# First attention of a two-layer tower on one core: projections from stacked fp16 halves, scores and projections in four column tiles

## The chip, the cores and the metric

The kernel runs on one core of a Trainium2 chip, in one launch. The metric is the device time of that core in microseconds. Before the change three runs took 3121.32, 3123.66 and 3124.05 us, median 3123.66 us. Nothing is split over cores, so there are no collectives and no other core to wait for.

## What is computed

The input is 16 sequences of 1024 token ids. A convolution-like embedding gives h [16, 1024, 64]; then come an attention, a mixture of experts, a second attention and a second mixture of experts, each on a normalised h. The change is in the first attention alone:

```python
H, D = 8, 32                                  # heads, width of a head
normed = (x - mu) / jnp.sqrt(var + EPS) * ln_gamma + ln_beta
q, k, v = jnp.split(normed @ W_qkv.T, 3, axis=-1)
gate = jax.nn.sigmoid(to_heads(x @ W_gate.T + b_gate))
scores = jnp.einsum('bhid,bhjd->bhij', q, k) * D ** (-0.5)
attn = jax.nn.softmax(scores, axis=-1)
out = jnp.einsum('bhij,bhid->bhjd', attn, v) * gate     # summed over the queries i
return x + out.reshape(B, N, H * D) @ W_final.T + b_final
```

Softmax runs over j and the sum over i, so each query tile of 128 rows adds its part to all 1024 outputs.

## The kernel before, in words

**Stages.** `build` emits one after the other an identity matrix, the embedding (it also starts the loads of all weights), a layer norm, `emit_attention0`, and then the later layers. The first attention takes from about 246 to 1760 us of the profiled execution.

**Units.** Per sequence (a batch here) there are 64 units: 2 groups of 4 heads, 8 query tiles, 4 heads. TensorE computes the score of a unit, 128 queries by 1024 keys, as two matmuls of 96 rows by 128 columns into a PSUM slot (L653). The 96 rows are three stacked products of fp16 halves (high q with high k, low q with high k, high q with low k), so that the score has nearly fp32 accuracy. VectorE takes the negated row maximum (L716), ScalarE the exponential with its row sum (L766), which frees the slot. There is a ring of three such slots, used in turn by everything that a batch writes to PSUM except the attention sums.

**Sums.** Every fourth unit VectorE inverts four row sums (L723) and GpSimd multiplies v by them (`vz`, L797). From eight units behind (`LAG = 8`) TensorE adds one quarter of a query tile's sums per unit: "av", four fp32 matmuls of 128 rows by 32 columns, one per head, each in a column tile of its own (L667). An fp32 matmul is two instructions in the profile, so av is 8.

**Other items.** Projections q, k, v and gate of two groups, the transposes xT of the next batch, and the output projection (proj, two halves) are spread over the units by three tables: `OWN` (second group of this batch), `PREV` (output of the batch before), `NEXT` (first group of the next batch). A table's number is the unit after which the item stands. Each engine walks the same list of events in order, and an engine takes from it what is its own; within a unit the order is score, out, av, values, table item. q, k, v, gate, xT and proj take a ring slot each; q, k and gate are read by ScalarE, xT, v and proj by VectorE. After q or k GpSimd splits the fp32 copy in a high and a low half (`high_q`, `low_q`, L803 and L808), and SyncE's queue then stacks them with 12 DMAs of 64 KB (L621). "stage" is three GpSimd operations that normalise the next batch (L813, L815), "base" two that add bias and residual to h (L819, L821). "values" is `rz` on VectorE and `vz` on GpSimd; "out" is VectorE's gated copy of the sums (L728).

The three event lists are a batch's own; the first batch has a prologue (`prep_events`), the middle 14 are one loop, the last has no next batch. At the end of a list each engine resets its semaphores one by one (`settle`, L66).

```python
OWN = {8: ("q", 1), 12: ("k", 1), 15: ("high_q", 1), 17: ("low_q", 1), 18: ("high_k", 1), 20: ("low_k", 1),
       27: ("v", 1), 29: ("gate", 1)}
PREV = {14: ("proj", 0), 34: ("proj", 1)}
if u % HG == 2 and (u > HG or has_prev):
    events.append(Event("values", (u // HG - 1) % queries))
```

Before, q, k, v and gate are fp32 matmuls with 64 rows from xT (L681 for q, k, gate; L687 for v).

Of the kernel before, what the change touches and what calls it, by code (L numbers as in the profile page):

```python
# [29 lines left out]
P = 128  # L30
# [65 lines left out]
def attention0_weights(ctx, nc, wqkv, wgate, bgate, wfin, bfin, gamma, beta):  # L96
    w = Weights(ctx, nc, "a0")
    w.w_n = w.tensor("w_qkv", [P, 3 * HEADS * DH], (lambda t: t[LOWER, :], wqkv))
    w.w_y = w.tensor("w_gate", [P, HEADS * DH], (lambda t: t[UPPER, :], wgate))
    w.w_f = w.tensor("w_fin", [P, GROUPS, D], (whole, wfin.rearrange("(g p) o -> p g o", p=P)))  # L100
    w.b_g = w.tensor("b_gate", [P, GROUPS], (whole, bgate))
    w.b_f = w.tensor("b_fin", [P, D], (whole, bfin.partition_broadcast(P)))

    w.aff = w.tensor("aff", [P, 2], (lambda t: t[LOWER, 0:1], gamma.unsqueeze(1)),
                     (lambda t: t[LOWER, 1:2], beta.unsqueeze(1)))
    return w
# [50 lines left out]
def emit_identity(nc, ctx, ident):  # L157
    with nc.semaphore("ident_zero") as zeroed, nc.Block() as block:
        @block.gpsimd
        def _(pool):  # L160
            pool.memset(ident[:, :], 0.0).then_inc(zeroed, 1)
            pool.wait_ge(zeroed, 1)
            pool.affine_select(out=ident[:, :], in_=ident[:, :], compare_op=ALU.not_equal, fill=1.0,
                               base=0, pattern=[[-1, P]], channel_multiplier=1)
# [308 lines left out]
LAG = 8  # L473

# [9 lines left out]
NEXT = {22: ("stage", 0), 25: ("base", 0), 32: ("xT", 0), 40: ("q", 0), 43: ("high_q", 0), 44: ("low_q", 0),  # L484
# [14 lines left out]
def prep_events():  # L499
    return [Event("stage"), Event("base"), Event("xT"), Event("q"), Event("high_q"), Event("low_q"),  # L500
            Event("k"), Event("high_k"), Event("low_k"), Event("v"), Event("gate")]
# [51 lines left out]
def emit_attention0(nc, h_sb, stats, ident, w):  # L553
    mean, r1, r2 = stats[:, 0, :], stats[:, 2, :], stats[:, 3, :]
    schedule = attention_schedule()
    with ExitStack() as ctx:
        sb = lambda name, shape, dt=F32: ctx.enter_context(nc.sbuf_tensor(name, shape, dt))
        w_n, w_y, w_f, b_g, b_f, aff = w.w_n, w.w_y, w.w_f, w.b_g, w.b_f, w.aff
        xT = sb("xT", [P, T])
        split_in = [sb(f"split_in{i}", [P, T]) for i in range(2)]  # L560
# [32 lines left out]
        staged = s("staged")  # L593
        copied = s("copied")
# [15 lines left out]
        def _(sp):  # L610
            def body(b, b_next, events):
                for e in events:
                    if e.kind not in ("low_q", "low_k"):
                        continue
# [8 lines left out]
                split_done.settle(sp)  # L623
# [3 lines left out]
        def _(pe):  # L627
# [3 lines left out]
            pe.wait_ge(w_scaled.sem, w_scaled.take())  # L631

            def body(b, b_next, events):
                unread = 0
                for e in events:
                    if e.kind in READER:
# [9 lines left out]
                        unread += (READER[e.kind] == "dve") - (e.slot_reader == "dve")  # L646
                        pe.wait_ge(free.sem, free.take())
                        if e.kind == "q" and e.n == 0 and unread:
                            xT_read = slot_free["dve"]
                            pe.wait_ge(xT_read.sem, xT_read.taken + unread)  # L650
                    if e.kind == "score":
                        for j in range(2):
                            last = nc.tensor.matmul(tile[:, j * HALF:(j + 1) * HALF],  # L653
                                                    q_st[e.group][:, e.head, e.tile * P:(e.tile + 1) * P],
                                                    k_st[e.group][:, e.head, j * HALF:(j + 1) * HALF],
                                                    start=True, stop=True)
# [20 lines left out]
                    elif e.kind in ("q", "k", "gate"):  # L677
                        col = e.n * P + (HEADS * DH if e.kind == "k" else 0)
                        weight, rows = (w_y, UPPER) if e.kind == "gate" else (w_n, LOWER)
# [19 lines left out]
                for q in (w_scaled, *slot_free.values(), out_free, vz_done, staged, *stacked):  # L699
# [4 lines left out]
        def _(dve):  # L704
# [46 lines left out]
        def _(act):  # L751
# [4 lines left out]
            def body(b, b_next, events):  # L756
                for e in events:
# [15 lines left out]
                    if e.kind in ("q", "k"):  # L773
                        i = 0 if e.kind == "q" else 1
                        nc.scalar.activation(split_in[i][:, :], tile[:, :], ACT.Copy,
                                             scale=(SCALE0, 1.0)[i]).then_inc(free.sem, 1)
                        act.drain().then_inc(copied.sem, 1)
                    elif e.kind == "gate":
                        nc.scalar.activation(gate[e.n][:, :], tile[:, :], ACT.Tanh, bias=b_g[:, e.n:e.n + 1],
                                             scale=0.5).then_inc(free.sem, 1)  # L780
# [5 lines left out]
        def _(pool):  # L786
# [4 lines left out]
            def body(b, b_next, events):  # L791
                for e in events:
# [29 lines left out]
                for q in (rz_done, copied, pool_done):  # L822
# [1111 lines left out]
```

## Time and profile before

| | |
|---|---|
| median of three runs | 3123.66 us (3121.32 to 3124.05) |
| the profiled execution | 3122.59 us, its span in the trace 3120.7 us |
| TensorE busy | 2822.1 us (90%), 19862 matmul instructions |
| VectorE busy | 2142.4 us (69%) |
| ScalarE busy | 2010.7 us (64%) |
| GpSimd busy | 1099.3 us (35%) |
| mean granted TensorE clock | 0.955 of full speed; 1.00 from 320 to 1760 us |

Busy shares are of the whole span. An engine counts as busy from the start of an instruction to its modelled end, so a TensorE that waits for the pipeline to empty counts as busy too. The busy share of a stage and the idle time in front of single instructions say more than the shares of the page.

### The profile page before, as it was taken

What the parts mean: (1) busy time and instruction counts of PE and PEld (TensorE: products, weight loads), DVE (VectorE), ACT (ScalarE), POOL (GpSimd) and SP (SyncE); (2) the same over time, 40 slices, a digit from 0 to 9 for tenths busy, and PEclk for the clock granted to TensorE, in tenths of its full rate; (3) what the DMA queues carried; (4) which work ended last, traced back from release to release, by engine and by line L of the source; (5) the groups of instructions that cost most, each with busy time, mean ns of one, the idle gap of its engine ahead of it and who ended that gap; (6) DMA issues with size and microseconds to landing.
All of it is one profiled execution on the core that took longest, in us unless ns stands there. A gap on an engine that the chain in (4) does not pass through costs nothing. (4 is left out here: it accounts for less than half of the span.)

```text
span 3120.7 us, 51201 instructions
## 1 busy us (share of the span) xinstructions
PE 2822.1 (90%) x19862; PEld 1147.9 (37%) x19862; DVE 2142.4 (69%) x3042; ACT 2010.7 (64%) x2973; POOL 1099.3 (35%) x1030
## 2 busy tenths in 40 slices
PE   6885999999999999999999589999997999999375
PEld 3442233333333333333333234444443454554221
DVE  3443988888898888898888854454443555555576
ACT  2233888888888888888888656666663433433153
POOL 5542233233233223223322234444443222222276
PEclk9996999999999999999999789999997999999687
DMA  7650111111111111111111000000000000000011
GB/s 190 177 148 21 42 42 30 30 40 33 28 40 40 26 35 40 25 35 40 32 29 41 1 1 1 0 0 0 0 0 1 1 0 0 0 0 0 7 52 49
DMA packets 59961, 99.70 MB, mean 32 GB/s; under 512 B 22849, under 2 KB 24002, under 8 KB 59906
## 3 DMA queue, kind: packets, MB, share of 16 engines
q1 hardware_dynamic: 48130, 56.99, 7.2%
q0 software_dynamic: 11776, 41.97, 4.6%
q8 instruction: 35, 0.57, 0.1%
q14 instruction: 20, 0.16, 0.0%
HBM read 44.37 MB, written 4.19 MB: 16 GB/s over the span
## 5 line engine op out<-in xcount | busy, mean ns | idle before, releaser
L716 DVE TENSOR_REDUCE nmax<-ring 128x1 f32<-128x1024 f32 x1024 | 1190.0, 1213 | 121.9 <-PE ring L653 120.8
L766 ACT ACTIVATE exps<-ring,nmax 128x1024 f32<-128x1024 f32 x1024 | 1140.3, 1114 | 201.2 <-DVE nmax L716 199.8
L667 PE MATMUL outT<-exps,vz 128*32 128x256 f32 x8192 | 640.6, 391 | 1.6 <-POOL vz L797 1.1
L653 PE MATMUL ring<-k_stack,q_stack 96*128 96x512 f16 x2048 | 619.1, 387 | 20.6 <-DMA k_stack<-split_lo 13.1
L797 POOL TENSOR_TENSOR vz<-v,rz 128x128 f32<-128x128 f32 x257 | 102.6, 399 | 1038.0 <-DVE rz L723 953.0
L1037 ACT ACTIVATE hid<-hps,b 128x1024 f32<-128x1024 f32 x256 | 283.3, 1113 | 178.6 <-PE hps L964 178.5
L667 PEld LDWEIGHTS outT<-exps,vz 128*32 128x32 f32 x8192 | 169.1, 108 | 419.0 <-issue 337.4
L1430 DVE TENSOR_SCALAR a<-sps 128x1024 f32<-128x1024 f32 x128 | 156.2, 1220 | 211.9 <-PE sps L1331 210.4
L1464 ACT ACTIVATE a<-a 128x1024 f32<-128x1024 f32 x128 | 135.3, 1057 | 253.6 <-DVE a L1430 253.6
L653 PEld LDWEIGHTS ring<-k_stack,q_stack 96*128 96x128 f16 x2048 | 120.7, 98 | 457.1 <-ACT exps L766 314.4
L985 PE MATMUL yps<-hid,w 128*64 128x512 f32 x1024 | 267.1, 600 | 5.9 <-ACT hid L1037 4.2
L1342 PE MATMUL ops<-a,v 128*128 128x512 f32 x512 | 243.5, 598 | 10.1 <-ACT a L1464 9.4
L1091 POOL TENSOR_TENSOR acc<-acc,term 128x512 f32<-128x512 f32 x112 | 142.5, 1272 | 270.4 <-DVE term L1218 270.4
L964 PE MATMUL hps<-xs,w1h 128*64 128x512 f16 x1024 | 198.9, 382 | 5.2 <-issue 5.2
L964 PE MATMUL hps<-xs,w1l 128*64 128x512 f16 x1024 | 198.7, 381 | 0.0
L766 ACT ACTIVATION_READ_ACCUMULATOR exps<-ring,nmax 128x1 f32 x1024 | 197.4, 193 | 0.0
L1218 DVE SCALAR_TENSOR_TENSOR term<-yps,b,wb 128x512 f32<-128x512 f32 x112 | 84.0, 750 | 117.4 <-PE yps L985 116.4
L244 POOL DMA_INDIRECT win<-in_table,idx x128 | 121.6, 950 | 88.5 <-PE psT L262 64.5
L681 PE MATMUL ring<-xT,w_qkv 64*128 64x512 f32 x256 | 131.8, 637 | 16.3 <-ACT exps L766 14.8
L262 PE MATMUL psT<-ident,win 128*128 128x128 f32 x640 | 93.5, 288 | 54.2 <-DVE winT L365 26.8
L1307 POOL TENSOR_TENSOR a_ql<-a_q,a_qh 128x1024 f16<-128x1024 f32 x16 | 42.0, 2627 | 282.1 <-DVE a_qh L1439 282.1
L365 DVE COPY winT<-psT 128x640 f32<-128x640 f32 x64 | 52.7, 823 | 126.6 <-PE psT L262 126.6
(238 smaller groups left out, 3728.0 us busy)
## 6 DMA issues: line engine op xcount, KB each, us to landing
q_stack<-split_hi SPq DMA_DIRECT2D x256, 64.0 KB, 2.0
k_stack<-split_hi SPq DMA_DIRECT2D x256, 64.0 KB, 2.0
q_stack<-split_lo SPq DMA_DIRECT2D x128, 64.0 KB, 2.0
k_stack<-split_lo SPq DMA_DIRECT2D x128, 64.0 KB, 2.0
out_h<-h SPq DMA_DIRECT2D x16, 256.0 KB
win<-in_table,idx POOLq DMA_INDIRECT x128, 3.9
w1f<-in_m_w SPq DMA_DIRECT2D x2, 512.0 KB
w<-in_m_w SPq DMA_DIRECT2D x1, 512.0 KB
```

Source lines behind the costliest of these rows:

```text
L653: last = nc.tensor.matmul(tile[:, j * HALF:(j + 1) * HALF], q_st[e.group][:, e.head, e.tile * P:(e.tile + 1) * P], k_st[e.group][:, e.head ...
L667: last = nc.tensor.matmul(outT[h * DH:(h + 1) * DH, quarter], vz[:, e.n % EG, h * DH:(h + 1) * DH], e_sb[:, e.n % EG, h, quarter], start=f ...
L681: last = nc.tensor.matmul(tile[:, j * HALF:(j + 1) * HALF], weight[rows, col:col + P], xT[rows, j * HALF:(j + 1) * HALF], start=True, stop ...
L716: nc.vector.tensor_reduce(nmax[:, e.head:e.head + 1], ring[e.slot][:, :], axis=AX.X, op=ALU.max, negate=True).then_inc(max_done.sem, 1)
L766: nc.scalar.activation(e_sb[:, k, e.head, :], tile[:, :], ACT.Exp, bias=nmax[:, e.head:e.head + 1], scale=1.0, accum_out=zsum[:, k, e.head ...
L964: last = nc.tensor.matmul(hps[ht % 2][half, cols], w1[:, ht, half], xs[par][:, cols], start=(n == 0), stop=(n == 1), skip_group_check=True)
L985: last = nc.tensor.matmul(yps[expert % 2][half * D:(half + 1) * D, :], w2_sb[:, ht, :], hid[ht % 2][:, half * HALF:(half + 1) * HALF], sta ...
L1037: nc.scalar.activation(hid[ht % 2][:, :], hps[ht % 2][:, :], ACT.Gelu, bias=b1_sb[:, ht:ht + 1], scale=1.0 / WS).then_inc(gelu_done.sem, 1)
L1091: step(nc.gpsimd.tensor_tensor(acc[:, :], acc[:, :], term[e % 2][:, :], ALU.add))
L1342: last = nc.tensor.matmul(ops_[:, cols], v_sb[par][:, m * P:(m + 1) * P], a_sb[m % 2][:, cols], start=(m == 0), stop=(m == TILES - 1), ski ...
L1430: nc.vector.tensor_scalar(a_sb[m % 2][:, :], sps[m % 2][:, :], 0.0, S1 ** -0.5, ALU.max, ALU.mult).then_inc(relu_done.sem, 1)
L1464: nc.scalar.activation(a_sb[m % 2][:, :], a_sb[m % 2][:, :], ACT.Square).then_inc(a_ready.sem, 1)
```

## The change

The two weight tensors are loaded twice, to both halves of the partitions, scaled by 64 and split into fp16 halves in the attention's prologue. xT is split on GpSimd (`high_x`, `low_x`) and stacked by four DMAs of 64 partitions into `n_stack` and `y_stack`. q, k and gate become 16 fp16 matmuls with 32 columns each, v 16 fp16 matmuls with 128 columns, a score 8 matmuls with 32 columns. NEXT is laid out anew. q waits for the stacks in place of a wait for xT's slot. PREV and OWN stay.

```diff
 def attention0_weights(...):
-    w.w_n = w.tensor("w_qkv", [P, 3 * HEADS * DH], (lambda t: t[LOWER, :], wqkv))
-    w.w_y = w.tensor("w_gate", [P, HEADS * DH], (lambda t: t[UPPER, :], wgate))
+    w.w_n = w.tensor("w_qkv", [P, 3 * HEADS * DH], (lambda t: t[UPPER, :], wqkv),
+                     (lambda t: t[LOWER, :], wqkv))
+    w.w_y = w.tensor("w_gate", [P, HEADS * DH], (lambda t: t[UPPER, :], wgate),
+                     (lambda t: t[LOWER, :], wgate))
...
-NEXT = {22: ("stage", 0), 25: ("base", 0), 32: ("xT", 0), 40: ("q", 0), 43: ("high_q", 0), 44: ("low_q", 0),
+NEXT = {21: ("stage", 0), 23: ("base", 0), 33: ("xT", 0), 35: ("high_x", 0), 36: ("low_x", 0), 43: ("q", 0),
+        45: ("high_q", 0), 46: ("low_q", 0),
         48: ("k", 0), 50: ("high_k", 0), 51: ("low_k", 0), 56: ("v", 0), 58: ("gate", 0)}
...
 def prep_events():
-    return [Event("stage"), Event("base"), Event("xT"), Event("q"), Event("high_q"), Event("low_q"),
+    return [Event("stage"), Event("base"), Event("xT"), Event("high_x"), Event("low_x"), Event("q"), Event("high_q"), Event("low_q"),
...
+        wn_hl = [sb(f"wn_{n}", [P, 3 * HEADS * DH], F16) for n in ("hi", "lo")]
+        wy_hl = [sb(f"wy_{n}", [P, HEADS * DH], F16) for n in ("hi", "lo")]
+        n_st = sb("n_stack", [P, T], F16)
+        y_st = sb("y_stack", [P, T], F16)
...
# SyncE
+                    if e.kind == "low_x":
+                        sp.wait_ge(split_done.sem, split_done.take())
+                        for dst, part, rows in ((n_st[LOWER, :], hi[0], LOWER), (n_st[UPPER, :], lo[0], LOWER),
+                                                (y_st[UPPER, :], hi[0], UPPER), (y_st[LOWER, :], lo[0], UPPER)):
+                            sp.dma_start(dst, part[rows, :]).then_inc(x_stacked.sem, 16)
...
# TensorE
-            pe.wait_ge(w_scaled.sem, w_scaled.take())
+            pe.wait_ge(w_scaled.sem, w_scaled.take(2))
...
+                        if e.kind == "q" and e.n == 0:
+                            pe.wait_ge(x_stacked.sem, x_stacked.take(4 * 16))
...
-                        if e.kind == "q" and e.n == 0 and unread:
-                            xT_read = slot_free["dve"]
-                            pe.wait_ge(xT_read.sem, xT_read.taken + unread)
                     if e.kind == "score":
                         for j in range(2):
-                            last = nc.tensor.matmul(tile[:, j * HALF:(j + 1) * HALF],
-                                                    q_st[e.group][:, e.head, e.tile * P:(e.tile + 1) * P],
-                                                    k_st[e.group][:, e.head, j * HALF:(j + 1) * HALF],
-                                                    start=True, stop=True)
+                            for c in range(HG):
+                                rows = slice(c * DH, (c + 1) * DH)
+                                last = nc.tensor.matmul(tile[rows, j * HALF:(j + 1) * HALF],
+                                                        q_st[e.group][:, e.head, e.tile * P + c * DH:
+                                                                      e.tile * P + (c + 1) * DH],
+                                                        k_st[e.group][:, e.head, j * HALF:(j + 1) * HALF],
+                                                        start=True, stop=True)
...
# q, k, gate
-                            last = nc.tensor.matmul(tile[:, j * HALF:(j + 1) * HALF], weight[rows, col:col + P],
-                                                    xT[rows, j * HALF:(j + 1) * HALF], start=True, stop=True)
+                            cols = slice(j * HALF, (j + 1) * HALF)
+                            for n in range(2):
+                                for c in range(HG):
+                                    rows = slice(c * DH, (c + 1) * DH)
+                                    last = nc.tensor.matmul(tile[rows, cols],
+                                                            weight[n][:, col + c * DH:col + (c + 1) * DH],
+                                                            stack[:, cols], start=(n == 0), stop=(n == 1),
+                                                            skip_group_check=True)
...
# v
-                            last = nc.tensor.matmul(tile[:, t * P:(t + 1) * P], xT[D:P, t * P:(t + 1) * P],
-                                                    w_n[D:P, col:col + P], start=True, stop=True)
+                            for n in range(2):
+                                last = nc.tensor.matmul(tile[:, t * P:(t + 1) * P], n_st[:, t * P:(t + 1) * P],
+                                                        wn_hl[n][:, col:col + P], start=(n == 0), stop=(n == 1))
...
-                for q in (w_scaled, *slot_free.values(), out_free, vz_done, staged, *stacked):
+                for q in (w_scaled, *slot_free.values(), out_free, vz_done, staged, x_stacked, *stacked):
...
# VectorE
-            nc.vector.tensor_scalar(w_f[:, :, :], w_f[:, :, :], 0.5, None, ALU.mult).then_inc(w_scaled.sem, 1)
+            nc.vector.tensor_scalar(w_f[:, :, :], w_f[:, :, :], 0.5 / WSA, None, ALU.mult).then_inc(w_chain.sem, 1)
+            for full in (w_n, w_y):
+                nc.vector.tensor_scalar(full[:, :], full[:, :], WSA, None, ALU.mult).then_inc(w_chain.sem, 1)
+            dve.wait_ge(w_chain.sem, w_chain.take(3))
+            for full, (high, low) in ((w_n, wn_hl), (w_y, wy_hl)):
+                nc.vector.tensor_copy(high[:, :], full[:, :]).then_inc(w_chain.sem, 1)
+                dve.wait_ge(w_chain.sem, w_chain.take())
+                nc.vector.tensor_tensor(low[:, :], full[:, :], high[:, :], ALU.subtract).then_inc(w_scaled.sem, 1)
...
                         if e.kind == "xT":
+                            dve.drain().then_inc(xT_ready.sem, 1)
...
# GpSimd
+                    elif e.kind == "high_x":
+                        pool.wait_ge(xT_ready.sem, xT_ready.take())
+                        nc.gpsimd.tensor_tensor(hi[0][:, :], xT[:, :], one[:, :].to_broadcast([P, T]),
+                                                ALU.mult).then_inc(pool_done.sem, 1)
+                        pool.wait_ge(pool_done.sem, pool_done.take())
+                    elif e.kind == "low_x":
+                        nc.gpsimd.tensor_tensor(lo[0][:, :], xT[:, :], hi[0][:, :],
+                                                ALU.subtract).then_inc(split_done.sem, 1)
```

Besides, ScalarE's scales are divided by 64, and one more semaphore of the identity's block is reset.

## Rows read from the trace of the kernel before

**Rows 1.** Windows, one batch and six plain units: busy (x instructions) per engine, clock, DMA

```profile
1017.80:1108.80 91.00, 89.72 (x734) 29.80 (x726) 80.17 (x87) 79.02 (x134) 27.86 (x29) 1.00 0.14 35
1022.40:1029.30 6.90, 6.62 (x60) 1.51 (x57) 6.90 (x9) 6.90 (x14) 0.80 (x2) 1.00 0.00 0
```

**Rows 2.** Timeline of PE: start, us, line, tile and operands [idle before]

```profile
1032.42 1.07 PE L667 MATMUL outT<-exps,vz 128*32 128x256 f32 x16
...
1042.03 0.60 PE L653 MATMUL ring<-k_stack,q_stack 96*128 96x512 f16 x2
1042.55 0.64 PE L667 MATMUL outT<-exps,vz 128*32 128x256 f32 x8
1043.12 0.61 PE L653 MATMUL ring<-k_stack,q_stack 96*128 96x512 f16 x2
```

**Rows 3.** Timeline of PE in the first mixture of experts

```profile
1896.62 0.38 PE L964 MATMUL hps<-xs,w1l 128*64 128x512 f16 x2
1896.94 0.18 PE L953 MATMUL side<-wrh,xs 128*128 128x8 f16 x1
...
1897.33 0.17 PE L954 MATMUL side<-wrl,xs 128*128 128x8 f16 x1
...
1899.18 0.38 PE L964 MATMUL hps<-xs,w1l 128*64 128x512 f16 x2
1899.39 1.02 PE L985 MATMUL yps<-hid,w 128*64 128x512 f32 x4
```

**Rows 4.** Timeline of three engines: a freed slot, and a score's maximum

```profile
283.97 1.11 ACT L766 ACTIVATE exps<-ring,nmax 128x1024 f32<-128x1024 f32 x1 [13.58 <-DVE nmax L716]
...
285.23 0.13 PEld L653 LDWEIGHTS ring<-k_stack,q_stack 96*128 96x128 f16 x2 [1.75 <-ACT exps L766]
...
1042.69 3.48 DVE L716 TENSOR_REDUCE nmax<-ring 128x1 f32<-128x1024 f32 x3
```

**Rows 5.** Timeline of ACT: exponentials next to items

```profile
1030.61 1.11 ACT L766 ACTIVATE exps<-ring,nmax 128x1024 f32<-128x1024 f32 x1
...
1043.95 1.11 ACT L766 ACTIVATE exps<-ring,nmax 128x1024 f32<-128x1024 f32 x1 [1.73 <-DVE nmax L716]
...
1061.12 1.11 ACT L766 ACTIVATE exps<-ring,nmax 128x1024 f32<-128x1024 f32 x1 [2.21 <-DVE nmax L716]
...
1078.82 1.11 ACT L766 ACTIVATE exps<-ring,nmax 128x1024 f32<-128x1024 f32 x1
...
1092.52 1.12 ACT L766 ACTIVATE exps<-ring,nmax 128x1024 f32<-128x1024 f32 x1 [0.74 <-DVE nmax L716]
```

**Rows 6.** Timeline of POOL from unit 18 to the stage of the next batch

```profile
1047.47 0.40 POOL L797 TENSOR_TENSOR vz<-v,rz 128x128 f32<-128x128 f32 x1 [1.86 <-DVE rz L723]
...
1049.80 2.13 POOL L808 TENSOR_TENSOR split_lo<-split_in,split_hi 128x1024 f16<-128x1024 f32 x1
1052.06 0.40 POOL L797 TENSOR_TENSOR vz<-v,rz 128x128 f32<-128x128 f32 x1
...
1054.86 1.04 POOL L815 TENSOR_TENSOR split_in<-split_in,stats 128x512 f32<-128x512 f32 x1 [0.18 <-POOL split_in L813]
```

**Rows 7.** Timeline of PE: the sums of unit 24, and three items

```profile
1029.54 1.98 PE L681 MATMUL ring<-xT,w_qkv 64*128 64x512 f32 x4 [0.52 <-ACT exps L766]
...
1040.19 2.00 PE L694 MATMUL ring<-w_fin,gated 128*128 128x64 f32 x16
...
1052.60 0.64 PE L667 MATMUL outT<-exps,vz 128*32 128x256 f32 x8
...
1056.65 2.05 PE L687 MATMUL ring<-w_qkv,xT 64*128 64x128 f32 x16
```

**Rows 8.** Timeline of SP in the prologue: DMA issues

```profile
265.07 2.48 SPq L621 DMA_DIRECT2D q_stack<-split_hi  x4
```

**Rows 9.** The page's DMA issues: size, us from issue to landing

```profile
q_stack<-split_hi SPq DMA_DIRECT2D x256, 64.0 KB, 2.0
```

**Rows 10.** Windows, five us with the densest instructions on PE

```profile
1747.00:1752.00 5.00, 3.93 (x67) 1.92 (x70) 1.90 (x5) 2.89 (x6) 1.15 (x3) 1.00 0.00 0
```

More of the change, by code:

```diff
@@ L162, in _ @@
             pool.wait_ge(zeroed, 1)
+            pool.sem_inc(zeroed, -1)
             pool.affine_select(out=ident[:, :], in_=ident[:, :], compare_op=ALU.not_equal, fill=1.0,
@@ L473 @@
 LAG = 8
+WSA = 64.0
 READER = {"score": "act", "q": "act", "k": "act", "gate": "act", "xT": "dve", "v": "dve", "proj": "dve"}
@@ L593, in emit_attention0 @@
         staged = s("staged")
+        xT_ready = s("xT_ready")
+        x_stacked = s("x_stacked")
+        w_chain = s("w_chain")
         copied = s("copied")
@@ L622, in body @@
                                          part[h * DH:(h + 1) * DH, :]).then_inc(stacked[e.n].sem, 16)
-                split_done.settle(sp)
+                for q in (split_done,):
+                    q.settle(sp)
             turns(sp, body)
@@ L630, in _ @@
             w.wait(pe)
-            pe.wait_ge(w_scaled.sem, w_scaled.take())
+            pe.wait_ge(w_scaled.sem, w_scaled.take(2))
             def body(b, b_next, events):
-                unread = 0
                 for e in events:
@@ L644, in body @@
                             pe.wait_ge(out_free.sem, out_free.take())
+                        if e.kind == "q" and e.n == 0:
+                            pe.wait_ge(x_stacked.sem, x_stacked.take(4 * 16))
                         free = slot_free[e.slot_reader]
-                        unread += (READER[e.kind] == "dve") - (e.slot_reader == "dve")
                         pe.wait_ge(free.sem, free.take())
-                        if e.kind == "q" and e.n == 0 and unread:
-                            xT_read = slot_free["dve"]
-                            pe.wait_ge(xT_read.sem, xT_read.taken + unread)
                     if e.kind == "score":
                         for j in range(2):
-                            last = nc.tensor.matmul(tile[:, j * HALF:(j + 1) * HALF],
-                                                    q_st[e.group][:, e.head, e.tile * P:(e.tile + 1) * P],
-                                                    k_st[e.group][:, e.head, j * HALF:(j + 1) * HALF],
-                                                    start=True, stop=True)
+                            for c in range(HG):
[5 more added lines that the diff above has]
+                                                        start=True, stop=True)
                         last.then_inc(score_done.sem, 1)
@@ L678, in body @@
                         col = e.n * P + (HEADS * DH if e.kind == "k" else 0)
-                        weight, rows = (w_y, UPPER) if e.kind == "gate" else (w_n, LOWER)
+                        weight, stack = (wy_hl, y_st) if e.kind == "gate" else (wn_hl, n_st)
                         for j in range(2):
-                            last = nc.tensor.matmul(tile[:, j * HALF:(j + 1) * HALF], weight[rows, col:col + P],
-                                                    xT[rows, j * HALF:(j + 1) * HALF], start=True, stop=True)
+                            cols = slice(j * HALF, (j + 1) * HALF)
[6 more added lines that the diff above has]
+                                                            skip_group_check=True)
                         last.then_inc(item_done["act"].sem, 1)
@@ L709, in _ @@
             nc.vector.tensor_scalar(b_g[:, :], b_g[:, :], 0.5, None, ALU.mult).then_inc(b_scaled.sem, 1)
-            nc.vector.tensor_scalar(w_f[:, :, :], w_f[:, :, :], 0.5, None, ALU.mult).then_inc(w_scaled.sem, 1)
+            nc.vector.tensor_scalar(w_f[:, :, :], w_f[:, :, :], 0.5 / WSA, None, ALU.mult).then_inc(w_chain.sem, 1)
[6 more added lines that the diff above has]
+                nc.vector.tensor_tensor(low[:, :], full[:, :], high[:, :], ALU.subtract).then_inc(w_scaled.sem, 1)
+            w_chain.settle(dve)
             def body(b, b_next, events):
@@ L775, in body @@
                         nc.scalar.activation(split_in[i][:, :], tile[:, :], ACT.Copy,
-                                             scale=(SCALE0, 1.0)[i]).then_inc(free.sem, 1)
+                                             scale=(SCALE0 / WSA, 1.0 / WSA)[i]).then_inc(free.sem, 1)
                         act.drain().then_inc(copied.sem, 1)
@@ L779, in body @@
                         nc.scalar.activation(gate[e.n][:, :], tile[:, :], ACT.Tanh, bias=b_g[:, e.n:e.n + 1],
-                                             scale=0.5).then_inc(free.sem, 1)
+                                             scale=0.5 / WSA).then_inc(free.sem, 1)
                 for q in (b_scaled, max_done, e_free, item_done["act"]):
@@ L821, in body @@
                         nc.gpsimd.tensor_tensor(h, h, yn[:, :, 0:D], ALU.add).then_inc(staged.sem, 1)
-                for q in (rz_done, copied, pool_done):
+                for q in (rz_done, copied, xT_ready, pool_done):
                     q.settle(pool)
```

## The prediction

> **What bounds the kernel now.** The first view is the page: TensorE is busy for 90% of the span, and the change cuts TensorE's work, so it seems worth much. The second is the windows [rows 1]. In one batch of the first attention TensorE is busy for 89.72 of 91.00 us, but ScalarE for 79.02 and VectorE for 80.17, and in six plain units, with no projection near, VectorE and ScalarE are busy for all of 6.90 us. The pace there is 4.59 us for four units (one `vz` to the next, 1047.47 to 1052.06 [rows 6]), 1.15 each, and it is VectorE's: a row maximum per unit and a reciprocal per four.
>
> The third view is TensorE's timeline [rows 2]. Two score matmuls take 0.52 us and av 0.57, together 1.09. The pure streaming is less: 16 av instructions (four groups of four column tiles) take 1.07 where 8 would, by 1042.55, show 0.64, so a group adds 0.215 and a unit of four groups streams for 0.86. The rest is emptying the array where the tile shape changes from `96*128` to `128*32` and back. The mixture of experts shows the same: from a pair in `128*64` to a matmul in `128*128` 0.32 us pass (1896.62 to 1896.94), from a pair to another of the same shape, though fp16 turns fp32, 0.21 (1899.18 to 1899.39) [rows 3]. So each switch costs some 0.1.
>
> The fourth is the slot's round. An exponential that starts at 0 gives its slot back at 1.26 (283.97 to 285.23), a score that starts on TensorE lets VectorE start 0.66 later (1042.03 [rows 2] to 1042.69 [rows 4]), and its exponential starts 1.26 behind that (1043.95 [rows 5]). Round: 3.18, for three slots 1.06 a unit, below the pace of 1.15. **A plain unit gains nothing** from a faster TensorE. What can be gained is ScalarE's idle time at the items, 91.00 - 79.02 = 12.0 us a batch [rows 1].
>
> **The change, part by part.** Times are from one profiled execution of 3122.6 us, span 3120.7, 1.1 below the median of 3123.66. I follow the exponentials through a batch; "exponential 8" is unit 8's.
>
> *Scores.* Four groups of column tiles in a unit, 0.86 to 0.9 us, no switch. Hidden behind VectorE's pace; worth nothing by itself. It lets TensorE catch up after an item.
>
> *q, k, gate.* Four groups, 0.9 us for 1.98 [rows 7]. Units 8 to 15 hold q, k, proj. Before they take 1043.95 - 1030.61 = 13.34 us [rows 5]. After: exponential 9 at 2.28 (VectorE's gated copy of 1.13 lies in front of row maximum 9, then 1.26; q's copy on ScalarE, about 1.1, lies beside it); units 10 to 12, whose sums come two quarters at a time and hold TensorE for 1.3 us, 3.53; exponential 13 with k's copy in front 2.28. That copy ends 1.02 behind the end of exponential 12, at 7.96, and its slot starts proj at 8.1. From proj's start to exponential 15 it is 3.76, as before (1040.19 [rows 7] to 1043.95). Sum 11.9: **1.45 us saved**.
>
> *The stage moved from 22 to 21.* This is the dear part. GpSimd works in order. Before, the low half of unit 20 ends at 1051.93, `vz` of unit 22 runs at 1052.06 to 1052.46, and the sums of unit 24, which need it, start at 1052.60 [rows 6, 7], so there is no slack. The stage comes behind it and ends at 1055.90, 3.44 us. With the stage first, `vz` ends at 51.93 + 3.44 + 0.45 = 1055.8 and the sums start at 1055.95, 3.35 late. TensorE is in order too: score 25 waits behind them (0.45), its maximum starts 0.66 later and its exponential 1.26 later, at 1058.35. On the old pace it is 1043.95 + 10 x 1.147 = 1055.4. The ring holds nothing against that: **2.95 us lost**. What was late there before, the base behind unit 26, is early now, but v covered it.
>
> *v, twice.* 16 instructions in 2.05 us before [rows 7]. After 16 fp16 matmuls with 128 columns. Their weight loads are as in the router's 16 matmuls, which start 26 ns apart (1896.94 to 1897.33 [rows 3]); the streaming of 128 columns is a quarter of 0.21. I take 0.055 each, 0.9 in all; bounds 0.055 and 0.128, today's. The slot comes at -1.05 against exponential 27, v is ready at about 0, VectorE copies for 1.14, maximum 28 follows, exponential 28 at 2.35, where it is 3.41 now (1.2 plus the idle 2.21 [rows 5]): **1.05 saved**, twice 2.1.
>
> *gate, twice.* TensorE's part shrinks by 1.1 us, from the 1.98 of q's shape [rows 7], but ScalarE's read of 1.1 covers most of it: 0.35 saved for both, between nothing and 2.2; nearer to nothing, since ScalarE has the same read either way.
>
> *xT and proj at 33 and 34.* Their matmuls stay fp32 in `128*128`. xT's read now holds VectorE 0.1 longer for its drain. Even.
>
> *q away from "out".* Before, q stood at 40, beside VectorE's gated copy. Now the copy stands alone (2.28 for a step of 1.15, 1.1 lost), q at 43 and k at 48 cost ScalarE's copies only. Exponentials 40 to 49 take 13.7 before (1078.82 to 1092.52 [rows 5]); after 2.28 + two copies of 1.12 + eight steps of 1.14 = 13.65. Even, 0.05 saved.
>
> *New GpSimd and DMA work in the batch.* high_x and low_x, 1.9 and 2.13 us (the row of 1049.80 and the time ahead of it [rows 6]), lie in GpSimd's gap between units 34 and 38. Four issues of 0.62 follow on SyncE's queue [rows 8], then 2.0 to landing for 64 KB [rows 9], say 2.5 to 3 for 128 KB. That is at 13 us behind exponential 33; q wants the stacks at 14. Hidden, with one us to spare. SyncE's twelve DMAs for q, started later than now, end about when k's twelve (7.5 us) may begin, and k's land some 2 us before the next batch's first score. TensorE has one reset more at the loop's end: 0.1 (between nothing and an issue of 0.62).
>
> Per loop batch: -1.45 + 2.95 - 2.1 - 0.35 - 0.05 + 0.1 = **-0.9**; 14 of them -12.6. The first batch has no proj: -0.7. The last has no stage: -3.0. Together -16.3.
>
> *Prologue.* On the path between xT and q: high_x, low_x, four issues, landing: 0.1 + 1.9 + 2.1 + 2.5 + 2.6 = 9.2; q itself is 1.8 shorter, at the halved clock. **+7.4**. The weight split on VectorE (seven small operations, some 3.6 us by elements) lies beside GpSimd's stage and base, 6 us before the transposes. If it weren't hidden it would cost the 3.6. Loads twice: 256 KB in a stage of 200 us; 0 to 1.
>
> Net -9: 3113.6 on the profiled execution, **3114** in the runs.
>
> On the matmul supply a row and a rule stand apart. The densest five microseconds hold 67 matmuls [rows 10], 75 ns each; a plain unit now wants 16 in 1.15 us, 72 each. The row is no limit, since a wait lies in it. The Trainium skill (TensorE: Matmul & The Clock Gate, "Wait — 56ns, not 53.3ns?") puts an issue through the sequencer at about 62 ns per matmul where hardware decoding is off. By it, as an estimate, 16 take 0.99, still under the pace, but units with two quarters of sums or with v stretch, and some 0.6 a batch of the gain goes: no change overall.
>
> **The rivals.** *A, the stage's delay doesn't bite* (the sums of unit 24 don't wait, or the ring bridges it). For it: three slots are ahead. Against: the order of the events and the times above. 15 x 2.95 = 44 less: 3070. Chance 0.10.
> *B, slower: TensorE's supply.* 32 instructions where a plain unit had 20. It decides from 72 ns per matmul on. At 75, 16 take 1.19, 0.045 above the pace, 64 x 16 of them 46 us: 3160. For it: no row shows a denser stretch of five us. Against: 26 ns in short bursts [rows 3]. Chance 0.12.
> *C, v's weight loads aren't hidden.* At 0.1 us each v takes 1.6, 0.7 more, twice a batch: 22 us, 3136. Against: the 26 ns. Chance 0.10.
> *D, supply at a milder price.* At 72 ns plain units just hold, but the four units a batch with two quarters of sums have 24 matmuls (1.73 us for 1.3 streamed) and v's two have 32 (2.30 for 1.76). Slots bridge most of it; 0.6 a batch is left, 9 us: 3123. Chance 0.08.
> *E, column tiles of fp16 don't overlap*, 8 x 0.21 a score: hundreds of us. Pairs of fp16 and fours of fp32 do overlap [rows 2, 3]. Chance 0.02.
> The forecast has 0.58; its own range is 3100 to 3126, as each of the ten steps may be 0.1 off.
>
> **How the numbers follow.** 0.2% is 6.2 us, about what can be told from no change. Faster (below 3117.4): two thirds of the forecast's case, A and a quarter of D, 0.38 + 0.10 + 0.02 = 0.50. Slower: B, C and E, 0.24. Same: the rest of the forecast's case and of D, 0.26. The range leaves out A, E and part of B: 3092 to 3150.
>
> **What would show it.** In the changed trace: no 0.1 us gap between score and av, plain pace still 1.15, and `PEld outT <- POOL vz` with one wait of over 3 us a batch at unit 24, followed by an exponential some 3 us late. v in 0.9 us, idle in front of exponential 28 near 1.2. The first score near 289 us, not 281.6. The forecast is wrong if the plain pace moves, if unit 24 has no such wait, or if q waits for the x stacks' DMAs in the loop.

## The result and the profile after

The changed kernel takes 3218.48 us (median of four runs, 3216.73 to 3220.56) where the one before takes 3122.79 beside it: ratio 1.0307, interval 1.0289 to 1.0325, some 96 us **slower**. The forecast was 3114, the range 3092 to 3150. The span of the profiled execution is 3214.9 us, against 3120.7.

First what stood neither in the rows nor in the argument ahead. The page has a line for the queue that carries instructions; after the change:

```profile
q8 instruction: 197, 3.23, 0.4%
```

The columns are packets, megabytes, share. Before, the same line had 35 packets and 0.57 MB. One packet is 16 KB in both. From the first branch back of the first attention's loop to the last one there is no packet before; after the change there are 11 or 12 in every turn.

The second view is the source view of the loop's own line, L617 now, the branches at the end of the 14 turns. Columns: queue, instruction, count, shortest / median / longest in ns, start of the first and the last.

```profile
L617 DVEq COMPARE_BRANCH  x14: 50/56/69, 470.8 to 1753.6; - x14
L617 PEldq COMPARE_BRANCH  x14: 76/4146/4891, 471.3 to 1754.2; - x14
```

The same of the kernel before:

```profile
L605 DVEq COMPARE_BRANCH  x14: 50/56/67, 467.3 to 1662.6; - x14
L605 PEldq COMPARE_BRANCH  x14: 76/207/214, 467.5 to 1662.8; - x14
```

TensorE's branch back takes 4.1 us in place of 0.2 (its shortest, 76 ns, is the last one, which isn't taken), while VectorE's is as it was. VectorE's row also gives a turn: (1753.6 - 470.8) / 13 = 98.7 us against (1662.6 - 467.3) / 13 = 91.95. The profiled spans differ by 94.2 us: thirteen turns of 6.7 are 87.5 of it, 3.5 come before the first branch and 3.2 behind the last.

What the branch does to the engines, in TensorE's timeline:

```profile
1059.51 0.61 PE L670 MATMUL ring<-k_stack,q_stack 96*32 96x512 f16 x8
1059.96 0.61 PE L685 MATMUL outT<-exps,vz 128*32 128x256 f32 x8
1064.92 1.04 PE L670 MATMUL ring<-k_stack,q_stack 96*32 96x512 f16 x8 [4.36 <-issue]
1065.73 1.09 PE L685 MATMUL outT<-exps,vz 128*32 128x256 f32 x8
1066.58 1.09 PE L670 MATMUL ring<-k_stack,q_stack 96*32 96x512 f16 x8
1067.44 1.09 PE L685 MATMUL outT<-exps,vz 128*32 128x256 f32 x8
```

and ScalarE's:

```profile
1061.70 1.11 ACT L800 ACTIVATE exps<-ring,nmax 128x1024 f32<-128x1024 f32 x1
1062.71 0.19 ACT L800 ACTIVATION_READ_ACCUMULATOR exps<-ring,nmax 128x1 f32 x1
1067.27 1.11 ACT L800 ACTIVATE exps<-ring,nmax 128x1024 f32<-128x1024 f32 x1 [4.37 <-DVE nmax L749]
1068.29 0.19 ACT L800 ACTIVATION_READ_ACCUMULATOR exps<-ring,nmax 128x1 f32 x1
1068.98 1.11 ACT L800 ACTIVATE exps<-ring,nmax 128x1024 f32<-128x1024 f32 x1 [0.50 <-DVE nmax L749]
```

TensorE's idle time of 4.36 us is put down to "issue": it waited for nothing of another engine. Inside it one stretch has traffic of the DMA engines (the last column is GB/s):

```profile
1061.80:1063.00 1.20, 0.00 (x0) 0.00 (x0) 0.00 (x0) 1.10 (x2) 0.00 (x0) 1.00 0.07 14
```

14 GB/s for 1.20 us are 16.8 KB. It is one packet of the instruction queue, on record from 1061.91 to 1063.35; TensorE's first weight load behind it starts at 1064.89. The ring of three slots bridges none of the idle time. After it score and sums take 1.71 us a unit (1064.92 to 1066.58, 1068.29) where they take 0.87 at full speed, and ScalarE waits 0.5 at each exponential for three more units. The windows show why; columns as in [rows 1], the last but two is the granted clock:

```profile
1064.90:1071.20 6.30, 6.28 (x64) 2.94 (x68) 3.83 (x5) 2.92 (x5) 0.39 (x1) 0.52 0.02 5
1072.00:1077.00 5.00, 3.96 (x64) 1.31 (x56) 5.00 (x7) 4.62 (x9) 0.40 (x1) 1.00 0.00 0
```

0.52 is nearly all of the stretch at the lower of the clock's two levels, 1.2 GHz. TensorE had stood still for 4.4 us before it. From the exponential of 1061.70 to that of 1068.98 it is two steps, 2.3 us at the pace of 1.15; they took 7.3, and the next two steps are 0.5 too long each. So the branch with its tail costs about 6 us in this turn.

The wait that the forecast put at unit 24 is there too. GpSimd, and TensorE beside it:

```profile
1097.94 1.04 POOL L855 TENSOR_TENSOR split_in<-h,stats 128x512 f32 x1
1099.16 1.04 POOL L855 TENSOR_TENSOR split_in<-split_in,stats 128x512 f32<-128x512 f32 x1 [0.18 <-POOL split_in L855]
1100.38 1.04 POOL L857 TENSOR_TENSOR split_in<-split_in,stats 128x512 f32<-128x512 f32 x1 [0.18 <-POOL split_in L855]
1101.38 0.40 POOL L831 TENSOR_TENSOR vz<-v,rz 128x128 f32<-128x128 f32 x1
```

```profile
1098.09 0.62 PE L670 MATMUL ring<-k_stack,q_stack 96*32 96x512 f16 x8
1101.83 1.08 PE L685 MATMUL outT<-exps,vz 128*32 128x256 f32 x8 [3.13 <-POOL vz L831]
1102.69 1.08 PE L670 MATMUL ring<-k_stack,q_stack 96*32 96x512 f16 x8
```

The three operations of the stage stand in front of `vz`, the sums of unit 24 wait 3.13 us for it [rows 6, 7 have the order of before], and again the clock is at half behind the wait (1.08 where 0.61 is usual).

### The profile page after: what moved, and what is told of

It reads as the page before. It is cut to its first block and busy times, and to the rows that moved or that the text cites. A ratio compares the mean times of both kernels' runs of the same rounds, so it can differ in the third digit from the quotient of the medians.

```text
span 3214.9 us, 65976 instructions
## 1 busy us (share of the span) xinstructions
PE 2680.1 (83%) x27158; PEld 1225.9 (38%) x27158; DVE 2159.2 (67%) x3048; ACT 2003.8 (62%) x2973; POOL 1164.6 (36%) x1062
## 5 line engine op out<-in xcount | busy, mean ns | idle before, releaser
L670 PE MATMUL ring<-k_stack,q_stack 96*32 96x512 f16 x8192 | 673.5, 406 | 191.6 <-ACT exps L800 70.4
L685 PE MATMUL outT<-exps,vz 128*32 128x256 f32 x8192 | 658.7, 404 | 56.8 <-POOL vz L831 48.7
L670 PEld LDWEIGHTS ring<-k_stack,q_stack 96*32 96x32 f16 x8192 | 159.3, 99 | 613.7 <-ACT exps L800 433.6
L685 PEld LDWEIGHTS outT<-exps,vz 128*32 128x32 f32 x8192 | 262.9, 117 | 301.7 <-POOL vz L831 83.2
L247 POOL DMA_INDIRECT win<-in_table,idx x128 | 121.5, 950 | 87.5 <-PE psT L265 63.8
L837 POOL TENSOR_TENSOR split_hi<-split_in,one 128x1024 f16<-128x1024 f32 x64 | 121.1, 1892 | 54.4 <-ACTq L811 54.4
L842 POOL TENSOR_TENSOR split_lo<-split_in,split_hi 128x1024 f16<-128x1024 f32 x64 | 136.9, 2139 | 3.8
```

The source lines that it names most:

```text
L670: last = nc.tensor.matmul(tile[rows, j * HALF:(j + 1) * HALF], q_st[e.group][:, e.head, e.tile * P + c * DH: e.tile * P + (c + 1) * DH], k ...
L685: last = nc.tensor.matmul(outT[h * DH:(h + 1) * DH, quarter], vz[:, e.n % EG, h * DH:(h + 1) * DH], e_sb[:, e.n % EG, h, quarter], start=f ...
```

## The experiments

The theory is that the loop body of TensorE, 1486 recorded instructions a turn before and 2400 after, no longer stays in its instruction memory, so that each taken branch waits for a fetch. The expectations call it F. Its rivals: the branch waits for something else that the change brought, a reset more or the x stacks (Q); each instruction has a price (S); or column tiles themselves are slow (T). "Instructions" are the matmuls and weight loads recorded on TensorE in one turn; waits and resets are not among them. A turn is the distance of VectorE's branches as above.

**Scores whole again.** The changed kernel with the old score loop:

```diff
-                            for c in range(HG):
-                                last = nc.tensor.matmul(tile[rows, ...], q_st[... e.tile * P + c * DH: ...], ...)
+                            last = nc.tensor.matmul(tile[:, j * HALF:(j + 1) * HALF],
+                                                    q_st[e.group][:, e.head, e.tile * P:(e.tile + 1) * P], ...)
```

> The changed kernel with the scores as before, two matmuls of 96x128; projections stay tiled, tables stay new. TensorE's loop body goes from 2400 to some 1630 recorded instructions. Theory F (the loop body no longer stays in TensorE's instruction memory, so its loop branch waits for a fetch): the branch takes 0.2 us and not 3.4 to 4.9, the instruction queue's packets fall from 197 to about 35, the half clock behind the branch goes; a loop turn falls from 98.8 us by about 6, less 1 for the tile switches that come back: 93 to 94, in all 3140 to 3150 us. Rival Q (the branch waits for something that the new resets or the x stacks brought): the branch stays near 4 us, 3220. Rival S (supply per instruction): branch unchanged, but plain units shorter.

3245.93 us, ratio to before 1.0402 (1.0385 to 1.042), a turn of 100.6 us. Every theory missed. With 1632 instructions the branch still takes 3.5 us and nine packets of instructions come in each turn (153 in all). That is no proof against a fetch, but the room is then below 1632 of these instructions. And it is slower than with 2400, for a reason that TensorE's timeline shows:

```profile
1087.23 1.01 PE L668 MATMUL ring<-k_stack,q_stack 96*128 96x512 f16 x2 [3.80 <-issue]
1088.17 1.08 PE L682 MATMUL outT<-exps,vz 128*32 128x256 f32 x8
1089.18 1.04 PE L668 MATMUL ring<-k_stack,q_stack 96*128 96x512 f16 x2
```

At half clock a unit with a whole score takes 1.95 us, with a tiled score 1.71, and the pace is 1.15: behind each wait TensorE is the bound, and there the tile switches cost. As an estimate: the mean granted clock of this kernel's loop is 0.92 (476.4 to 1783.9 us), which is 16 us of a turn at the lower level, or eight such units of 0.24 each, and the turn is 1.9 longer than the changed kernel's. No run tests that sum.

**Column tiles in 32 and in 40 of the 64 scores.**

```diff
+                            if e.n >= 32:      # 40 in the other
+                                last = nc.tensor.matmul(tile[:, ...], q_st[... e.tile * P:(e.tile + 1) * P], ...)
+                                continue
                             for c in range(HG):
```

> The changed kernel with column tiles in the scores of units 0 to 31 alone, units 32 to 63 whole: some 2016 instructions in the loop body. Theory F, with room for 2048 instructions: branch 0.2 us, turn 92.5 to 93.5, 3130 to 3145 us. If the room is smaller, as 3220. Rival Q: branch near 4 us.

> Column tiles in the scores of units 0 to 39: some 2112 instructions, just over 2048. Theory F: the branch is back at some 4 us and instructions are fetched in each turn, total 3210 to 3220 us, a jump of some 80 us against units 0 to 31 for 96 more instructions. Rival S (each instruction costs): in between, some 10 us more than with 32.

3196.70 us (1.0234, 1.0217 to 1.0251) and 3203.67 us (1.0265, 1.0248 to 1.0283). No jump at 2048, the room that the expectations took: the medians of the branch are 3.43 and 3.53 us, and ten packets come in a turn on average in both. That 1632 instructions are slower than 2016 and 2112 speaks against a price per instruction, but the kernels differ in their tiles too; the small additions and the written-out loop below decide it.

**The kernel before, scores in short matmuls.** Nothing of the change is in it:

```diff
-                        for j in range(2):
-                            last = nc.tensor.matmul(tile[:, j * HALF:(j + 1) * HALF], ...)
+                        for j in range(8):
+                            last = nc.tensor.matmul(tile[:, j * P:(j + 1) * P], ...)
```

> The kernel before, with nothing of the change, but each score in 8 matmuls of 96x128 with 128 keys in place of 2 with 512: 2254 instructions in the loop body, no column tiles, same tables. Theory F: branch 3.4 to 4.9 us, the clock falls behind it, some 6 us a turn and so 3205 to 3220 us. Rival Q and rival T (column tiles themselves slow the loop): within 0.5% of before.

3228.88 us, 1.0346 (1.0328 to 1.0363), a turn of 99.9. No column tiles, no added reset, no x stacks, and a loss of the same kind is there:

```profile
L605 PEldq COMPARE_BRANCH  x14: 76/3608/3751, 462.8 to 1761.9; - x14
```

```profile
q8 instruction: 187, 3.06, 0.4%
```

The short matmuls cost nothing elsewhere in the turn, as ScalarE's timeline across the branch shows:

```profile
1064.17 1.11 ACT L766 ACTIVATE exps<-ring,nmax 128x1024 f32<-128x1024 f32 x1
...
1078.03 1.11 ACT L766 ACTIVATE exps<-ring,nmax 128x1024 f32<-128x1024 f32 x1 [0.39 <-DVE nmax L716]
```

These are five steps; they take 13.86 us where 5.7 is the pace. The difference of 8.1 is all of what the turn is longer than before (99.9 - 91.95 = 8.0). This leaves the size of the body.

**The same kernel before, with 48 and with 96 instructions more** (units 0 to 3 and 0 to 7 alone in short matmuls):

```diff
+                        parts = 8 if e.n < 4 else 2      # 8 in the other
+                        step = T // parts
+                        for j in range(parts):
+                            last = nc.tensor.matmul(tile[:, j * step:(j + 1) * step], ...)
```

> The kernel before with the scores of units 0 to 3 in 8 matmuls of 128 keys each: 48 instructions more, 1534 in the loop body, just under six blocks of 256. Theory F with a limit at six blocks: still no fetches within a turn, 3120 to 3128 us. With a limit below: branch over 3 us and 3190 to 3215.

> The kernel before with the scores of units 0 to 7 in 8 matmuls: 1582 instructions in the loop body, between 1534 (no fetches) and 1632 (9 a turn). A limit at six blocks of 256 gives fetches and a branch over 3 us, 3190 to 3225 us; a limit above gives 3122.

3121.10 us (0.9996, 0.9986 to 1.0006) with 1534 instructions, 3121.76 (1.0003, 0.9993 to 1.0013) with 1582; branch 0.2 us, 35 and 36 packets. The branch with 1582 and, from the experiment with whole scores, with 1632:

```profile
L605 PEldq COMPARE_BRANCH  x14: 76/208/214, 466.6 to 1661.9; - x14
```

```profile
L617 PEldq COMPARE_BRANCH  x14: 76/3486/3813, 476.7 to 1784.3; - x14
```

A limit at six blocks of 256 (1536 instructions, as the expectations had it) is refuted. By these runs it lies between 1582 and 1632, and it is a cliff: 96 instructions more cost nothing, at 1632 the branch takes 3.5 us. The two ends come from different kernels, whose waits and resets are not counted here, so the place of the cliff is a rough one.

**No column tiles at all, 1488 instructions.** The changed kernel with whole scores and q, k, gate over all 128 columns:

```diff
-                                for c in range(HG):
-                                    last = nc.tensor.matmul(tile[rows, cols], weight[n][:, col + c * DH:...], ...)
+                                last = nc.tensor.matmul(tile[:, cols], weight[n][:, col:col + P],
+                                                        stack[:, cols], start=(n == 0), stop=(n == 1))
```

> The changed kernel with no column tiles at all: scores whole as before, q, k and gate as fp16 halves over all 128 columns (4 matmuls each, as many instructions as the fp32 form of before), tables new. Loop body about 1490 instructions, as before's 1486. Theory F, now with a limit somewhere from 1486 to 1632: no fetches within a turn, branch 0.2 us; what is left is the stage in front of the sums of unit 24 (3.1 us of waiting), so a turn of 91.5 to 92.5 and 3125 to 3140 us. Rival Q (resets, x stacks): branch stays over 3 us, some 3215.

3155.20 us (1.0107, 1.0089 to 1.0125), 63 less than the changed kernel. The branch is at 0.2 us and the packets at 35, with the resets and the x stacks still in place: Q falls. The time is 15 to 30 above what was expected, since the stage's wait costs more than I had it: a turn is 93.8 us.

**Stage and base back at 22 and 25,** in that kernel and in the changed one:

```diff
-NEXT = {21: ("stage", 0), 23: ("base", 0), ...
+NEXT = {22: ("stage", 0), 25: ("base", 0), ...
```

> The same with stage and base at units 22 and 25 as before. The wait of the sums of unit 24 goes, 3 to 4 us a turn: turn 88 to 89, 3070 to 3085 us, faster than before by 1.2 to 1.7%. Rival (the stage's place is worth nothing since the ring bridges it): as the run without it.

> The changed kernel with stage and base at units 22 and 25 as before and nothing else. The exponential of unit 25 no longer starts 3.6 us late and the clock has no second dip: 3.6 to 4.5 us a turn for 15 turns, 3150 to 3165 us. The branch stays at 3.4 to 4.9 us.

3080.62 us (0.9871, 0.9853 to 0.9889) and 3149.09 us (1.0095, 1.0077 to 1.0113). The stage's place costs 75 us without column tiles and 69 with them, 5.0 and 4.7 a turn (93.8 to 88.8; 98.7 to 94.0). The first is **faster than before by 1.3%**. Two of its turns that follow each other, from one stage to the next:

```profile
945.17:1034.77 89.60, 85.36 (x738) 26.53 (x736) 81.52 (x88) 79.48 (x135) 31.83 (x32) 0.98 0.17 41
1034.77:1122.93 88.16, 83.90 (x738) 26.09 (x736) 81.46 (x88) 79.19 (x135) 31.83 (x32) 1.00 0.17 42
```

In the second ScalarE is busy for 79.19, as before (79.02 [rows 1]); what went is its idle time, from 12.0 to 9.0 us. The first has a stretch at the half clock (0.98 on average) and is 1.4 us longer.

**TensorE's loop written out,** in the changed kernel, in the one with the stage back, and in the kernel before. The other engines keep their loops.

```diff
+            if eng is nc.tensor:
+                for b in range(1, NB - 1):
+                    body(b, b + 1, schedule[2])
+            else:
                 with eng.Fori(1, NB - 1) as b:
                     body(b, b + 1, schedule[2])
```

> The changed kernel with TensorE's loop over the 14 middle batches written out (the other engines keep their loops): no TensorE branch in the first attention. Theory F: the 3.9 us at each turn and the half clock behind it go, 13 times about 6 us, so 3130 to 3145 us; what is left against before is the stage's place. This is the kernel that the recorded forecast of 3114 described. Rival (the same code size costs wherever it is fetched, also in a straight line): 3200 or more.

> The same with stage and base at 22 and 25. Theory F: 3149 less 13 x 5.2 = 3080, within 10 us of the kernel without column tiles (3081), as plain units are paced by VectorE. If column tiles are worth something of their own beyond fp16 projections, 3060 to 3070.

> The control: the kernel before with TensorE's loop written out. Theory F: 1486 instructions a turn stayed in memory and the branch cost 0.2 us, so 3115 to 3124 us. If straight-line code costs by itself: slower.

3132.19 us (1.0038, 1.0025 to 1.005), 3079.27 (0.9866, 0.9849 to 0.9882) and 3120.28 (0.9994, 0.9985 to 1.0004). The changed kernel becomes 86 us faster by that one edit, and its instructions are fetched all the same:

```profile
q8 instruction: 167, 2.74, 0.4%
```

The control takes as long as the kernel before, though it fetches 75 packets more:

```profile
q8 instruction: 110, 1.80, 0.2%
```

So the fetches cost nothing in a straight line; it is the jump back that waits. The control also gives the packet's size in instructions: 75 / 13 = 5.8 packets a turn for 1486, some 258 each. ScalarE's waits for row maxima, in one batch of this kernel (total us, times, longest), are near ScalarE's idle time of before [rows 1], 12.0; the longest of them is the one at unit 24:

```profile
ACT exps L804 <- DVE nmax L753: 11.4, 9, 2.7
```

How much of the stage's cost is its wait and how much the clock behind it, two turns of this same kernel tell apart. TensorE, and the exponentials of units 25 and 28:

```profile
1063.13 0.64 PE L689 MATMUL outT<-exps,vz 128*32 128x256 f32 x8 [3.13 <-POOL vz L835]
1065.51 1.11 ACT L804 ACTIVATE exps<-ring,nmax 128x1024 f32<-128x1024 f32 x1 [2.72 <-DVE nmax L753]
1070.26 1.11 ACT L804 ACTIVATE exps<-ring,nmax 128x1024 f32<-128x1024 f32 x1 [1.23 <-DVE nmax L753]
...
1154.30 1.08 PE L689 MATMUL outT<-exps,vz 128*32 128x256 f32 x8 [3.12 <-POOL vz L835]
1157.53 1.11 ACT L804 ACTIVATE exps<-ring,nmax 128x1024 f32<-128x1024 f32 x1 [3.57 <-DVE nmax L753]
1163.86 1.11 ACT L804 ACTIVATE exps<-ring,nmax 128x1024 f32<-128x1024 f32 x1 [1.71 <-DVE nmax L753]
```

and the windows around them:

```profile
1061.00:1067.00 6.00, 3.47 (x60) 1.86 (x61) 3.30 (x5) 3.28 (x7) 4.64 (x6) 1.00 0.37 90
1153.00:1160.00 7.00, 5.71 (x56) 2.40 (x56) 2.85 (x4) 2.93 (x5) 4.14 (x5) 0.53 0.41 103
```

The wait is the same, but behind the first TensorE keeps its full clock (1.00) and behind the second it has half (0.53). At half clock exponential 25 comes 0.85 later, and from there to exponential 28 it is 6.33 us in place of 4.75, together 2.4 us on top of the wait. With the stage back and TensorE's loop written out, all scores and projections in column tiles (3079.27) and none of them (3080.62) take the same time.

## Why the prediction was wrong

**The step that failed** is one that the sum didn't have: the end of the loop. The part on scores counted four groups of column tiles in time, and rival B their 32 instructions as a rate of supply. Neither asked what a longer body does at the branch. The only line on the loop's end was "one reset more ... 0.1". In its place the runs show about 6 us a turn (86 us for the loop): the branch's fetch (4.1 us in place of 0.2) and the half clock behind it. It is a matter of how many instructions the body has, shown from both sides: added to the kernel before it brings the loss (3228.88), taken from the changed kernel it goes (3155.20 without column tiles, 3132.19 without the branch). The page of before could have raised the question: 35 packets of the instruction queue, none of them from the first branch back to the last.

The rule on such a branch is in the Trainium skill (Runtime: NRT & Kernel Launch, "Instruction fetch mechanics"): each engine's instructions come in blocks of 16 KiB, TensorE has room for 128 KiB or 2048 instructions, and a taken branch whose target isn't in the current window of two pages waits for the fetch of its page. The wait and the 16 KB packets agree with this case. The numbers don't: 1632 recorded instructions already bring fetches in every turn, and 1582 bring none, though they fill six blocks and not two.

**What held.** The kernel with TensorE's loop written out (3132.19) is the one that the sum described (3114, on 3122.6 of before). Its steps one by one:

*A plain unit gains nothing.* Shown: column tiles everywhere and nowhere take the same time (3079.27, 3080.62). The mean granted clock of their loops is 0.98 and 0.99. The rows of after agree, since behind the projections exponentials come at the old pace.

*Switches cost 0.1 and go.* At full clock score and av take 0.87 together now, 1.09 before (1042.03 to 1043.12 [rows 2]), so the two switches of a unit were 0.11 each.

```profile
1071.76 0.61 PE L685 MATMUL outT<-exps,vz 128*32 128x256 f32 x8
1072.19 0.61 PE L670 MATMUL ring<-k_stack,q_stack 96*32 96x512 f16 x8
1072.63 0.61 PE L685 MATMUL outT<-exps,vz 128*32 128x256 f32 x8
```

*The stage in front of the sums of unit 24.* Place, cause and length were right: 3.13 us of waiting on TensorE, `vz` last. The size was short: 2.95 a turn forecast, 5.0 and 4.7 measured (93.8 to 88.8, 98.7 to 94.0), and 3.5 between the two kernels without TensorE's branch ((3132.19 - 3079.27) / 15). The late exponential by itself is 2.7 where the clock holds, near the forecast, and 3.6 where it falls. The half clock behind the wait, which the sum left out, is worth 2.4 us in the pair of turns above.

*v.* 0.055 us a matmul was taken; 1106.57 to 1106.97 holds eight at 0.057. Rival C falls.

```profile
1106.57 0.23 PE L712 MATMUL ring<-wn_hi,n_stack 128*128 128x128 f16 x1
...
1106.97 0.22 PE L712 MATMUL ring<-wn_lo,n_stack 128*128 128x128 f16 x1
```

*The savings together.* Without the stage's wait the sum was -3.85 a turn, from 91.95 to 88.1. Measured are 88.8 on average without column tiles, 0.7 short, and 88.16 in the turns that keep the full clock: the items were summed rightly, and the clock was left out again. Before, it was 1.00 through the whole loop. Now TensorE has less to do, and around unit 40 it falls in about half of the turns without column tiles, and in nearly all of them with column tiles (3079.27):

```profile
1055.00:1058.40 3.40, 1.81 (x28) 0.47 (x24) 3.40 (x4) 3.15 (x6) 0.15 (x1) 0.97 0.55 128
1058.40:1061.80 3.40, 3.40 (x36) 1.73 (x32) 2.77 (x4) 2.34 (x4) 0.40 (x1) 0.53 0.00 0
```

The 18 us from 3114 to 3132.19 are these two, the stage at 0.6 for 15 turns and the 0.7 for 14. (The sum's own last step, 3113.6 and 1.1, makes 3114.7.)

*The prologue.* The first score starts at 288.80, forecast "near 289", and at 281.64 before.

```profile
288.80 2.75 PE L670 MATMUL ring<-k_stack,q_stack 96*32 96x512 f16 x24 [18.17 <-DMA k_stack<-split_lo]
```

**The rivals.** A (no delay from the stage) falls by its own row. B, TensorE's supply, had a loss and the wrong mechanism: it priced each instruction, and 32 instructions a unit are issued at the pace (VectorE is busy for 5.00 of 5.00 us from 1072 on), and only the jump back waits. That its 3160 lies on the side of the result is luck. E falls by the same rows, where eight tiled matmuls take 0.44, and D by the pair 3079.27 and 3080.62. The signs that I had set for the plain pace, unit 24, v, exponential 28 (idle 1.06 in the changed kernel, 1.23 in the written-out one) and the first score were met, and no wait in the loop is put down to the stacks' DMAs. None of the signs covered the loop's end.

**What stays open.** Where exactly from 1582 to 1632 the limit lies, and why below 2048. At 258 a packet, 1632 instructions fill 6.3 packets and nine come in each turn; for 2254 it is 8.7 and eleven, for 2400 9.3 and 11.7, where the same body written out fetches 9.4. So each jump back costs two to three packets more than the body holds. Fetches that run some blocks ahead of the branch, and push out the loop's first ones, would fit that; no run tests it. The stage's place costs 5.0 and 4.7 us a turn in two pairs, where the loop's mean granted clock falls with it by 0.03 (0.99 to 0.96, 0.96 to 0.93), and 3.5 in the third, where it falls by 0.01 (0.98 to 0.97). In the first pair all thirteen turns between the branches get a stretch at half clock behind unit 24, on top of the five or six at unit 40; in the third ten turns get one behind unit 24, and at unit 40 three have one where twelve had it. What makes the clock fall behind one wait of 3.1 us and not behind another is open.

## What to carry to other kernels

Count the instructions of a loop's body per engine before and after, not only their time: here a body 10% longer than before (1632 for 1486) made each branch back 3.3 us longer, though nothing was short of instructions within the turn, and the sign to look for is packets of the instruction queue inside a turn. Where the body must grow, write the loop out on that engine alone, or use the form with fewer instructions (fp16 halves over all 128 columns gave the same time as column tiles, 1.3% faster than before with the stage in its old place). In a queue that works in order, an operation moved one event earlier is moved in front of everything that the next event holds: ask who waits for that.

## What the runs showed of the hardware

A TensorE loop whose turn records 1582 instructions is kept and branches back in 0.2 us; with 1632 it takes 3.5 us, with 2400 4.1 us, and fetches nine to twelve packets of 16 KB a turn. In straight-line code such fetches cost nothing that can be measured (110 packets in place of 35, 0.9994 of before). Idle times of 3.1 to 4.4 us on TensorE are mostly followed by a stretch at the half clock, but not always: the same wait of 3.1 us was followed by the full clock in one turn and by half in the next, where that cost 2.4 us more. At the half clock four column tiles are worth what they are not at full clock, 1.71 us a unit in place of 1.95. The clock was 1.00 through the whole loop before; with less work on TensorE it was 0.98 or 0.99 even in the fastest kernels.
